# Frequency layer: where in ScalarE's step the pair two steps ahead is normalised

## The chip, the cores and the metric

The kernel runs on one core of one Trainium2 chip. The metric is the device time of one execution in microseconds (us). Before the change it is 6837.97 us, the median of three runs (6835.13 to 6840.24). TensorE, VectorE, ScalarE and GpSimd are written PE, DVE, ACT and POOL in the profile; SyncE (SP) issues DMAs here, and so does ScalarE's queue (ACTq).

## The reference, cut to what matters

Four residual layers follow each other on x of shape (32, 16, 256, 256). Each normalises x by groups of channels, puts the result through some 3x3 convolution, and adds it to x. The change is in the third layer, which works on row spectra:

```python
X = jnp.fft.rfftn(x, axes=(-2, -1), norm='backward')
Yr = _rconv(Xr, wr) - _rconv(Xi, wi) + b_real[:, None, None]
Yi = _rconv(Xr, wi) + _rconv(Xi, wr) + b_imag[:, None, None]
return jnp.fft.irfftn(lax.complex(Yr, Yi), axes=(-2, -1), norm='backward')
...
x = x + _L2_conv_ref(_gn(x), L2_conv_w_real, L2_conv_w_imag, L2_conv_b_real, L2_conv_b_imag)
```

The kernel computes it with a discrete Fourier transform along a row (a matmul), a mixing of channels and neighbouring rows whose weights depend on the frequency group (a matmul), and an inverse transform along the row (a matmul). Every matmul operand is held as two float16 parts, high and low, and three passes (high by high, high by low, low by high) give nearly float32 precision.

## The kernel before, in words

`network` runs two direct convolutions, then `frequency_layer` (from 3.40 to 5.93 ms of the profiled span), then a quantised convolution. `frequency_layer` goes over T = 32 samples; a sample has 16 pairs of row blocks (PAIRS = 16), so 512 pairs in all. Four samples make one turn of a hardware loop (N = 64 steps): the last seven turns begin at a loop head on every engine, and the last turn stands unrolled behind the loop. Each engine has a `step(u, k)` that works on several pairs at different stages; `stage(fn, u, k, lag, ...)` calls `fn` for the pair that lies `lag` steps behind k.

One pair j passes through these stages, with the engine and the line of each:

- load, SP L1071: two DMAs of 128 KB into one of eight slots `fl_xs`. The slot is free when DVE has done the results of pair j-8 (L1343), and SP waits for that. SP's step is: transpose of pair k-4, then load of pair k.
- normalise, ACT L1241: `fl_xn`, 128x512 float32. It waits for the load and for the fold of pair j-2.
- fold, POOL L1281: two instructions, sums and differences of mirrored columns, into `fl_sd`.
- high, ACT L1197: the float16 high part into `fl_xp`, once the fold of j has been done and the transpose of pair j-2 has landed.
- low, POOL L1287: the low part. POOL's step is: fold of pair k, then low part of pair k-1, so the fold of j+1 stands ahead of the low part of j.
- transpose, SP L1077: a DMA transpose into `fl_xt`, once the low part is done.
- transform, PE L1107: 24 matmuls into `fl_pd`. They wait for the transpose of j and for DVE's low part of the spectra of pair j-1 (`z_low`).
- spectra, ACT L1202 (high part) then DVE L1314 (low part), into `fl_z`.
- mixing, PE L1122: 48 matmuls into `fl_pm`; then ACT L1209 (high) and DVE L1314 (low) into `fl_yt`.
- inverse, PE L1137 and L1141: 14 matmuls into `fl_pi`; then DVE: results L1343, and L1348 to L1350 for statistics.
- store, ACTq L1217: two DMAs of 256 KB, every second pair.

PE's step is: transform of k-2, mixing of k-3, inverse of k-4. DVE's step is: spectra k-2, mixed k-3, results k-4. Once per sample, in three steps that follow each other, `edges` brings in the rows at the image's border: in its first step ACT copies `ut` (L1223), waits for four PE matmuls (L1152), and makes `fl_u` and `fl_zu` (L1225 to L1230), all ahead of its high part; the second and third step have one part each behind the spectra and behind the mixed (L1233, L1236).

ACT's step, lines 1249 to 1261, is what the change rewrites. `normalise` stands in it for the pair two steps ahead (k+2), and nothing else in the step depends on it. ScalarE takes its instructions in the order in which they stand, so a wait in front of one holds all that stands behind it; issuing a DMA from ACTq can lie beside an instruction that ScalarE is still at. The order before is: edge part 0, high (k), normalise (k+2), spectra (k-2), edge part 1, mixed (k-3), edge part 2, store (k-5, where odd).

Of the kernel before, what the change touches and what calls it, by code (L numbers as in the profile page):

```python
# [189 lines left out]
def stage(fn, u, k, lag, first, n):  # L190

    if 0 <= k - lag < n:
        fn(u, k - lag)
    elif k < lag and not first:
        fn(u - 1, k - lag + n)
# [794 lines left out]
def frequency_layer(nc, gate, x, y, par, paru, uoff, sums, mix, edge, bias_w, agg, high, low, t_):  # L990
# [10 lines left out]
    LOT, N = 4, 4 * PAIRS  # L1001

    def sample(u, k):
        return u * LOT + k // PAIRS

    def each(fn):
        return lambda u, k: fn(sample(u, k), k % PAIRS)

    def within(k, last):
        return k < N and not (last and k >= N - PAIRS)  # L1010
    with ExitStack() as ctx:
        def sb(n, shape, dt=F32):
            return ctx.enter_context(nc.sbuf_tensor(f"fl_{n}", shape, dt))
# [15 lines left out]
        cpq, cpq_high, first = sb("cpq", [128, 2 * W], F16), sb("cpq_high", [128, W], F16), sb("first", [128, W], F16)  # L1029
# [154 lines left out]
        def _(act):  # L1184
# [36 lines left out]
            def edges(t, part):  # L1221
                if part == 0:
                    nc.scalar.activation(ut[:], sums[:, t, :], ACT.Copy).then_inc(edge_copy, 1)  # L1223
                    hold(act, edge_product, 3 * t + 1, gate)
                    nc.scalar.activation(u48[:], ps_c[0:48, 0:W], ACT.Copy, scale=paru[0:48, t, 1:2]  # L1225
                                         ).then_inc(edge_copy, 1)
                    hold(act, edge_copy, 5 * t + 2, gate)
                    nc.scalar.activation(zu[0:48, 1:2], u48[:, 0:1], ACT.Identity, bias=uoff[0:48, bass.ds(t, 1)])
                    nc.scalar.activation(zu[0:48, 2:NK], u48[:, 1:NK - 1], ACT.Copy)
                    nc.scalar.activation(zu[64:112, 2:NK + 1], u48[:, NK - 1:W], ACT.Copy).then_inc(edge_copy, 1)  # L1230
                elif part == 1:
                    act.wait_ge(edge_product, 3 * t + 2)
                    nc.scalar.activation(du[:], ps_c[:, W:2 * W], ACT.Copy).then_inc(edge_copy, 1)  # L1233
                else:
                    act.wait_ge(edge_product, 3 * t + 3)
                    nc.scalar.activation(cpq_high[:], ps_c[:, 0:W], ACT.Copy).then_inc(edge_copy, 1)  # L1236
# [7 lines left out]
            def edge_part(u, k, first, last, part):  # L1244
                if first and k == part:
                    edges(0, part)
                elif within(k, last) and k % PAIRS == AHEAD + part:
                    edges(sample(u, k) + 1, part)

            def step(u, k, first, last):  # L1250
                edge_part(u, k, first, last, 0)
                stage(each(high), u, k, 0, first, N)
                if k + 2 < N:
                    each(normalise)(u, k + 2)
                elif not last:
                    each(normalise)(u + 1, k + 2 - N)
                stage(each(spectra), u, k, 2, first, N)
                edge_part(u, k, first, last, 1)
                stage(each(mixed), u, k, 3, first, N)
                edge_part(u, k, first, last, 2)  # L1260
                stage(each(store), u, k, 5, first, N)

            normalise(0, 0)
            normalise(0, 1)
            body = steps(step, 5, N, lambda u: None)
            with act.Fori(0, T // LOT - 1) as u:
                body(u, False)
# [409 lines left out]
```

## Time and profile before

| what | value |
|---|---|
| median of three runs | 6837.97 us (6835.13 to 6840.24) |
| profiled execution, its own time | 6834.27 us |
| its span | 6832.5 us |
| mean granted TensorE clock | 0.971 |
| PE busy over the span | 6128.1 us (90%) |
| DVE busy | 5285.5 us (77%) |
| ACT busy | 3636.9 us (53%) |
| POOL busy | 2379.3 us (35%) |

The profile comes from one execution. Of the idle time ahead of an instruction it says what ended it (`<-`). PE is the matmuls, PEld the weight loads beside them, SPq and ACTq the queues on which DMAs are issued. A DMA row's duration is that of its issue; the transfer lands later.

### The profile page before, as it was taken

The page shows a single profiled execution, that of the slowest core. Times are in us where ns is not written, and L with a number is a line of the kernel's source. Part 1 is how long each engine was busy: PE and PEld are TensorE (multiplying, and loading weights), DVE is VectorE, ACT ScalarE, POOL GpSimd, SP SyncE. Part 2 cuts the span into 40 slices and gives each one's busy share as a digit, 9 for nine tenths or more (in the row PEclk, how much of TensorE's full clock was granted, in tenths as well). Part 3 has the DMA queues.
Part 4 walks back from the last instruction along what each step waited for, and adds up shares of the span by engine and source line. Part 5 has one row for each costly group of instructions (what it writes and reads, how often), then busy time and mean ns, then how long its engine had stood idle before and what let it go on. Part 6 is the DMA issues. An engine that isn't in the chain of part 4 may idle for free. (4 is left out here: it accounts for less than half of the span.)

```text
span 6832.5 us, 182269 instructions
## 1 busy us (share of the span) xinstructions
PE 6128.1 (90%) x63538; PEld 3842.0 (56%) x63602; DVE 5285.5 (77%) x7748; ACT 3636.9 (53%) x5338; POOL 2379.3 (35%) x2204
## 2 busy tenths in 40 slices
PE   5999999996999999997199999999999999788888
PEld 2444444443444444443088888888888888633333
DVE  5899998985666666665787878787878788799998
ACT  5666666643444444442255555555545555377777
POOL 2000000001000000000355555555545555499999
PEclk9999999998999999998599999999999999899999
DMA  5666666655666666663177878887877788699998
GB/s 174 219 219 218 219 219 217 216 177 171 203 198 202 198 201 203 198 201 121 32 164 158 168 159 166 158 168 158 166 155 167 159 165 166 151 327 332 332 331 306
DMA packets 1011934, 1343.00 MB, mean 197 GB/s; under 512 B 652781, under 2 KB 658159, under 8 KB 1010927
## 3 DMA queue, kind: packets, MB, share of 16 engines
q1 hardware_dynamic: 861806, 897.60, 50.9%
q10 hardware_dynamic: 149504, 437.14, 19.5%
q8 instruction: 386, 6.32, 0.4%
q14 instruction: 238, 1.94, 0.1%
HBM read 543.31 MB, written 536.87 MB: 158 GB/s over the span
## 5 line engine op out<-in xcount | busy, mean ns | idle before, releaser
L514 PE MATMUL c_ps<-c_xp,c_wt 128*128 128x512 f16 (+1 forms) x9216 | 2180.9, 382 | 144.5 <-DMA c_hp<-c_xp 73.8
L514 PEld LDWEIGHTS c_ps<-c_xp,c_wt 128*128 128x128 f16 x9216 | 894.0, 98 | 1241.5 <-issue 182.8
L1122 PE MATMUL fl_pm<-mix,fl_z 128*128 128x128 f16 (+1 forms) x24576 | 1143.7, 207 | 3.2 <-issue 3.2
L1122 PEld LDWEIGHTS fl_pm<-mix,fl_z 128*128 128x128 f16 x24576 | 1088.1, 99 | 60.5 <-issue 16.9
L758 DVE SCALAR_TENSOR_TENSOR c_ys<-c_ps,c_xs 128x512 f32<-128x512 f32 x1024 | 684.1, 686 | 533.7 <-PE c_ps L522 532.9
L1287 POOL TENSOR_TENSOR fl_xp<-fl_sd,fl_xp 128x512 f16<-128x512 f32 x512 | 594.7, 1162 | 881.5 <-ACT fl_xp L1197 880.7
L1554 POOL TENSOR_TENSOR qc_ys<-qc_ys,qc_xs 128x512 f32<-128x512 f32 x512 | 851.4, 1700 | 16.5 <-ACT qc_ys L1532 16.4
L522 PE MATMUL c_ps<-c_hp,c_wt 96*128 96x512 f16 (+1 forms) x3072 | 844.0, 383 | 0.0
L1281 POOL TENSOR_TENSOR fl_sd<-fl_xn 128x256 f32<-128x256 f32 x1024 | 724.5, 729 | 327.6 <-ACT fl_xn L1241 256.1
L1137 PE MATMUL fl_pi<-fl_idft,fl_yt 128*128 128x256 f16 x6144 | 814.4, 273 | 0.0
L740 DVE TENSOR_TENSOR c_xp<-c_xf,c_xp 128x1024 f16<-128x1024 f32 x512 | 624.7, 1220 | 185.3 <-ACT c_xp L604 135.5
L985 POOL TENSOR_TENSOR mix<-fw_total,mix 128x1536 f32 x16 | 51.7, 3229 | 1745.8 <-ACT mix L976 1745.8
L764 DVE BATCH_NORM_STATS2 c_stats<-c_ys 128x6 f32<-128x512 f32 x1024 | 653.4, 680 | 0.0
L1137 PEld LDWEIGHTS fl_pi<-fl_idft,fl_yt 128*128 128x128 f16 x6144 | 567.0, 98 | 59.5 <-DVE fl_yt L1314 0.2
L601 ACT ACTIVATE c_xf<-c_xs,par 128x1024 f32<-128x1024 f32 x256 | 317.6, 1241 | 530.2 <-DVE c_ys L758 244.2
L1241 ACT ACTIVATE fl_xn<-fl_xs,pars 128x512 f32<-128x512 f32 x512 | 413.7, 808 | 321.0 <-DMA fl_xs<-x 311.1
L1584 PE MATMUL qc_ps<-qc_xq,base3h 128*128 128x510 bf16 (+1 forms) x1504 | 413.8, 383 | 179.4 <-DMA qc_hq<-qc_xq 142.7
L1209 ACT ACTIVATE fl_yt<-fl_pm 128x512 f16<-128x512 f32 x512 | 304.6, 595 | 443.3 <-PE fl_pm L1122 442.4
L1107 PE MATMUL fl_pd<-fl_dft,fl_xt 128*64 128x129 f16 x12288 | 450.7, 222 | 92.7 <-DVE fl_z L1314 46.0
L1314 DVE SCALAR_TENSOR_TENSOR fl_z<-fl_pd,fl_z 128x516 f16<-128x516 f32 x512 | 353.9, 691 | 224.3 <-ACT fl_z L1202 205.5
L1314 DVE SCALAR_TENSOR_TENSOR fl_yt<-fl_pm,fl_yt 128x512 f16<-128x512 f32 x512 | 352.8, 689 | 189.8 <-ACT fl_yt L1209 185.0
L1532 ACT ACTIVATE qc_ys<-qc_ps,out_bias,out_scale 128x512 f32<-128x512 f32 x512 | 396.6, 776 | 184.2 <-PE qc_ps L1588 176.2
(169 smaller groups left out, 8078.5 us busy)
## 6 DMA issues: line engine op xcount, KB each, us to landing
x<-c_ys ACTq DMA_DIRECT2D x512, 512.0 KB, 4.0
c_xs<-in_x SPq DMA_DIRECT2D x256, 512.0 KB, 4.3
c_xs<-x SPq DMA_DIRECT2D x256, 512.0 KB, 4.2
fl_xs<-x SPq DMA_DIRECT2D x1024, 128.0 KB, 3.1
x<-fl_ys ACTq DMA_DIRECT2D x512, 256.0 KB, 4.0
qc_xs<-x SPq DMA_DIRECT2D x256, 512.0 KB, 5.2
out<-qc_ys SPq DMA_DIRECT2D x256, 512.0 KB, 4.3
c_hp<-c_xp SPq DMA_DIRECT2D x1024, 32.5 KB, 2.4
```

Source lines behind the costliest of these rows:

```text
L514: nc.tensor.matmul(ps[i % BANKS][:, :, to], wt[:, we, w, :], xp[:, d, slot, 2 * j:2 * j + 2, frm], start=s == 1 and n == 0, stop=False)
L522: last = nc.tensor.matmul(ps[i % BANKS][:, :, to], wt[0:96, we, 3 + s, :], hp[0:96, e, at:at + 2, frm], start=False, stop=s == 2)
L740: last = nc.vector.tensor_tensor(xp[:, 1, slot, :, data], xf[:, k % 2], xp[:, 0, slot, :, data], ALU.subtract)
L758: nc.vector.scalar_tensor_tensor(out=out, in0=ps[(2 * k + j) % BANKS][:], scalar=1.0 / (XSCALE * WSCALE), in1=xs[:, x_slot(e, q), 2 * j:2 ...
L764: nc.vector.bn_stats(stats[:, e, 2 * p + j, :], ys[:, slot, 2 * j:2 * j + 2, :]).then_inc(stats_done, 1)
L1107: last = nc.tensor.matmul(ps_d[64 * ri:64 * ri + 64, b, NK * h:NK * h + NK], xt[:, k % 2, d, b, ri, 64 * h:64 * h + 64], dft16[:, w, ri, : ...
L1122: last = nc.tensor.matmul(bank[:, i0:i1, h, :], z[:, k % 2, d, b, h, shift:shift + 128], mix[:, w, g, 64 * c0:64 * c1], start=shift == 1 a ...
L1137: nc.tensor.matmul(to, yt[:, k % 2, d, b, i, :], idft16[:, w, i, :], start=i == 0 and n == 0, stop=False)
L1281: last = nc.gpsimd.tensor_tensor(sd[:, k % 2, :, f], xn[:, k % 2, :, 0:128], xn[:, k % 2, :, 255:127:-1], op)
L1287: nc.gpsimd.tensor_tensor(xp[:, k % 2, 1], sd[:, k % 2], xp[:, k % 2, 0], ALU.subtract).then_inc(x_low, 1)
L1314: return nc.vector.scalar_tensor_tensor(out=parts[1], in0=src, scalar=scale, in1=parts[0], op0=ALU.mult, op1=ALU.subtract)
L1554: nc.gpsimd.tensor_tensor(to, to, xs[:, k, 2 * j:2 * j + 2, :], ALU.add).then_inc(added, 1)
```

## The change

ScalarE's `normalise` of the pair k+2 moves from behind the high part to the end of the step, behind the high parts of the spectra and of the mixing's result and behind the edge parts 1 and 2, and ahead of the store. No instruction is added or removed, and no other engine's program is touched.

```diff
             def step(u, k, first, last):
                 edge_part(u, k, first, last, 0)
                 stage(each(high), u, k, 0, first, N)
+                stage(each(spectra), u, k, 2, first, N)
+                edge_part(u, k, first, last, 1)
+                stage(each(mixed), u, k, 3, first, N)
+                edge_part(u, k, first, last, 2)
                 if k + 2 < N:
                     each(normalise)(u, k + 2)
                 elif not last:
                     each(normalise)(u + 1, k + 2 - N)
-                stage(each(spectra), u, k, 2, first, N)
-                edge_part(u, k, first, last, 1)
-                stage(each(mixed), u, k, 3, first, N)
-                edge_part(u, k, first, last, 2)
                 stage(each(store), u, k, 5, first, N)
```

## Rows read from the trace of the kernel before

**Rows 1.** The page, part 1: busy us (share of the span) and instructions.

```profile
PE 6128.1 (90%) x63538; PEld 3842.0 (56%) x63602; DVE 5285.5 (77%) x7748; ACT 3636.9 (53%) x5338; POOL 2379.3 (35%) x2204
```

**Rows 2.** Windows: stretch, its us, busy PE PEld DVE ACT POOL, PEclk, DMA share, GB/s.

```profile
3413.00:5945.00 2532.00, 2416.64 (x44422) 2156.57 (x44419) 2012.52 (x3256) 1300.54 (x2252) 1302.54 (x1519) 0.99 0.79 161
```

**Rows 3.** Waits, 3390 to 5945 us: who waited for whom; total us, times, longest.

```profile
ACT fl_xn L1241 <- DMA fl_xs<-x: 311.1, 236, 4.0
...
PE fl_pd L1107 <- DVE fl_z L1314: 46.0, 65, 2.4
...
PE fl_pd L1107 <- issue: 23.7, 6, 5.7
PE fl_pd L1107 <- DMA fl_xt<-fl_xp: 21.5, 29, 2.5
```

**Rows 4.** Timeline of a step without edges: start, us, engine, line [idle before].

```profile
4503.68 0.88 PE L1107 MATMUL fl_pd<-fl_dft,fl_xt 128*64 128x129 f16 x24
...
4505.69 0.81 ACT L1241 ACTIVATE fl_xn<-fl_xs,pars 128x512 f32<-128x512 f32 x1 [2.31 <-DMA fl_xs<-x]
...
4506.19 1.92 SPq L1077 DMA_TRANSPOSE fl_xt<-fl_xp  x1
4506.40 0.58 ACT L1202 ACTIVATE fl_z<-fl_pd 128x516 f16<-128x516 f32 x1
...
4507.02 0.70 DVE L1314 SCALAR_TENSOR_TENSOR fl_z<-fl_pd,fl_z 128x516 f16<-128x516 f32 x1 [0.63 <-ACT fl_z L1202]
...
4508.16 0.88 PE L1107 MATMUL fl_pd<-fl_dft,fl_xt 128*64 128x129 f16 x24
```

**Rows 5.** Timelines of ACT, DVE and PE in a first edge step.

```profile
4534.81 0.80 ACT L1241 ACTIVATE fl_xn<-fl_xs,pars 128x512 f32<-128x512 f32 x1
...
4535.51 0.58 ACT L1202 ACTIVATE fl_z<-fl_pd 128x516 f16<-128x516 f32 x1
...
4536.13 0.70 DVE L1314 SCALAR_TENSOR_TENSOR fl_z<-fl_pd,fl_z 128x516 f16<-128x516 f32 x1 [2.61 <-ACT fl_z L1202]
...
4536.97 0.88 PE L1107 MATMUL fl_pd<-fl_dft,fl_xt 128*64 128x129 f16 x24 [0.75 <-DVE fl_z L1314]
```

**Rows 6.** Timeline around a load that lands late.

```profile
5595.68 0.81 ACT L1241 ACTIVATE fl_xn<-fl_xs,pars 128x512 f32<-128x512 f32 x1 [2.66 <-DMA fl_xs<-x]
...
5597.86 0.88 PE L1107 MATMUL fl_pd<-fl_dft,fl_xt 128*64 128x129 f16 x24 [0.90 <-DVE fl_z L1314]
```

**Rows 7.** Timeline behind ACT's loop head.

```profile
4367.27 0.80 ACT L1241 ACTIVATE fl_xn<-fl_xs,pars 128x512 f32<-128x512 f32 x1
...
4369.34 0.88 PE L1107 MATMUL fl_pd<-fl_dft,fl_xt 128*64 128x129 f16 x24 [1.60 <-DVE fl_z L1314]
```

**Rows 8.** Timeline around a transpose that lands late.

```profile
4250.26 0.88 PE L1107 MATMUL fl_pd<-fl_dft,fl_xt 128*64 128x129 f16 x24
...
4253.32 0.60 ACT L1209 ACTIVATE fl_yt<-fl_pm 128x512 f16<-128x512 f32 x1 [1.07 <-PE fl_pm L1122]
...
4254.61 1.16 POOL L1287 TENSOR_TENSOR fl_xp<-fl_sd,fl_xp 128x512 f16<-128x512 f32 x1 [0.62 <-ACT fl_xp L1197]
...
4256.14 1.32 SPq L1071 DMA_DIRECT2D fl_xs<-x  x2
4256.26 0.81 ACT L1241 ACTIVATE fl_xn<-fl_xs,pars 128x512 f32<-128x512 f32 x1 [1.83 <-DMA fl_xs<-x]
...
4257.35 1.41 POOL L1281 TENSOR_TENSOR fl_sd<-fl_xn 128x256 f32<-128x256 f32 x2 [1.58 <-ACT fl_xn L1241]
...
4257.67 1.26 SPq L1077 DMA_TRANSPOSE fl_xt<-fl_xp  x1
...
4258.01 1.27 ACTq L1217 DMA_DIRECT2D x<-fl_ys  x2
...
4264.98 0.88 PE L1107 MATMUL fl_pd<-fl_dft,fl_xt 128*64 128x129 f16 x24 [1.21 <-DMA fl_xt<-fl_xp]
```

**Rows 9.** All 512 transposes of line 1077, from issue to landing.

```profile
DMA to landing us min/median/max: 3.0/4.1/7.7
```

## The prediction
> **What bounds the kernel now.** I read the page's busy times first: PE is at work for 6128.1 us, 90% of the span [rows 1]. ScalarE at 53% is bound by nothing of its own, so the change can only pay where ScalarE is late for someone. The second view is the layer's own stretch: of 2532.0 us PE is busy for 2416.64, DVE for 2012.52, ACT for 1300.54, at a granted clock of 0.99 (the 2.4 GHz level), with the DMA engines 0.79 busy [rows 2]. So 115 us, 1.7% of the kernel, is all that any reordering here could give back, and PE's idle time is the only currency. The third view says what ends it: ahead of the transform (L1107) PE waits 46.0 us in 65 places for DVE's low part of the spectra, 21.5 us in 29 places for a transpose, and 23.7 us in 6 places for "issue", which are PE's own loop heads [rows 3]. The transform is where all stages meet. The rest of the 115 us is small gaps and slow issue after those heads; I give none of it to the change.
>
> The fourth view is one plain step. Transforms start at 4503.68 and 4508.16 us: a step is 4.48 us, all PE work. ScalarE's normalise waits 2.31 us for its load, until 4505.69; the spectra's high part, whose transform ended at 4504.56, stands behind it and starts at 4506.40; DVE's low part runs 4507.02 to 4507.72, and the next transform needs it at 4508.16 [rows 4]. It holds by 0.44 us. ScalarE's normalise waits so in 236 of 512 steps, 311.1 us in all [rows 3]; most of that is absorbed, and the 46.0 us are what is not.
>
> **The change part by part.** It adds and removes nothing, and moves one instruction of 0.81 us past two (in three steps of sixteen, past an edge part too). No DMA is moved past another: the store keeps its place behind all of them.
>
> *The spectra leave normalise's shadow.* Between the starts of normalise and spectra lie 0.70 us (4534.81 and 4535.51) [rows 5], plus normalise's wait for its load where it has one. Three kinds of places:
>
> First, the step with edge part 0, once per sample from 0 to 30. ScalarE has waited for the edge products and comes late to its high part; normalise then takes 0.70 us ahead of the spectra, and the transform waits 0.75 us for DVE, starting at 4536.97 [rows 5]. With the spectra at 4534.81, DVE's part starts at 4535.43 instead of 4536.13 and the transform at 4536.27. DVE is idle there for 2.61 us, so it takes the gain. 28 of these waits are 0.75 us long and the last three 0.57: 28 x 0.70 + 3 x 0.57 = 21.3 us.
>
> Second, late loads. One row: normalise is held until 5595.68, by 2.66 us, and the transform then waits 0.90 us for the spectra [rows 6]. Third, ScalarE's loop heads: normalise at 4367.27 comes ahead of the spectra, and the transform waits 1.60 us [rows 7]; there only 0.70 can be had, since the high part in front stays. The two kinds share what is left of the 46.0 us: 46.0 - 22.7 = 23.3 us in 34 places (the 31 edge steps hold 28 x 0.75 + 3 x 0.57 = 22.7). I followed these 34: in some DVE itself is late, from the sample's statistics, or a transpose is due 0.1 us later anyway. I take 13 us; the ends are 6 and 20.
>
> *Normalise comes later, and with it fold, low part and transpose.* This is the cost. Take the step of [rows 8] and count from its transform at 4250.26. Now: mixed starts at +3.06, the high part follows it, the low part runs +4.35 to +5.51; SP is busy issuing a load until 4257.46, and so the transpose is issued at +7.41. In a plainer step SP is free sooner and issues it at +6.99 (4506.19 against a transform at 4499.20, one step ahead of the first row) [rows 4]. After: mixed at +3.06, normalise about 0.5 behind its start at +3.56, ending +4.37; the fold starts 0.28 later, as it does between 4257.07 and 4257.35, and takes 1.41: +6.06. The low part stands behind that fold in POOL's order, so it is held: 0.18 + 1.16 more, +7.40; the transpose goes out at +7.6. Steps with a store end at the same place, since the fold is again what comes last. The low part is 1.9 us later, but SP's load covers most: the transpose itself is 0.2 to 0.6 us later.
>
> Its transform starts three steps on, at +13.44. That leaves 13.44 - 7.6 = 5.8 us for a transfer with a median of 4.1 and a longest of 7.7 us [rows 9], where it had 6.0 to 6.4. Of the 29 late transposes [rows 3] those already held by SP gain nothing; about half get 0.4 us later, 6 us. I add as many again that are just in time now and late by 0.2 to 0.3 then: 4 us. Behind the loop heads two transforms come together with fewer microseconds in hand, 7 x 0.4 = 3 us. Together 13 us; the ends are 5 (only half of the present late ones move) and 50 (the rival below).
>
> *Normalise's own wait.* It moves some 2 to 3 us back against a load whose issue does not move, so nearly all of the 311.1 us should go; the cover is real, because the store behind it now starts beside it. The layer's first steps fill about 1 us sooner (spectra of the first pair no longer wait for the fifth load).
>
> Sum: -21.3 - 13 - 1 + 13 = -22.3. I shade it to -20, for what is earlier in time but meets a transpose. 6834.27 - 20 = 6814 on the profiled execution's scale. That execution is 3.7 us under the median of the three runs, and 0.9 below the lowest; going half of the way towards the median gives **6816 us**, 0.3% below 6838.
>
> *A rule against the change.* The row first: the one transpose shown late was issued at 4257.67, 0.34 us ahead of two stores at 4258.01, and landed only just before 4264.98, 7.2 us on, against a median of 4.1 [rows 8, 9]. After the change each transpose of a step with a store goes out at +7.6, about 0.2 us ahead of stores at +7.8. The Trainium skill, "DMA: Bandwidth & Descriptors", section "Queues, rings and completion order", says that each DMA engine takes turns between the queues that have work, a packet at a time. By that rule a transpose that used to be half done when the stores arrive would share the engines from its start. The rule gives no time here, and the sum goes by rows.
>
> **The rivals.**
>
> *A. Forecast, 0.60:* the wait for DVE shrinks, transposes get a little later.
>
> *B. Transposes collide with the stores and become the bound, 0.16.* Place: the transform of even pairs, about 190 of the 512 outside the edge steps. Price: a late transpose costs 21.5 / 29 = 0.74 us at present. The gain of 35.3 us is used up when (35.3 + 21.5) / 0.74 = 77 of them are late. If half of the 190 are, 95 x 0.74 = 70, less 21.5 is 49 us more waiting, net +14: 6850; in the worst reading above (7.6 + 7.2 - 13.44 = 1.4 us each in 60 steps, 84 us, 62 more) it is +27: 6863. For it: [rows 8], and DMA 0.79 busy. Against it: the transfer's median of 4.1 us leaves 1.7 us, and in steps without a store nothing collides.
>
> *C. Only half of the gain arrives, 0.20.* The transform freed from the spectra meets the transpose or DVE's own lateness, or 45 transposes are late: -5 to -13 us, 6825 to 6833. For it: at some of the 34 places the transpose is due right behind; DVE has 2012 us of work in 2532.
>
> *D. The transposes do not get later at all, 0.04.* ScalarE's steps run more evenly without load waits, loads find freer queues, and the present 21.5 us shrink by a third: -35.3 - 7, about 42 in all: 6794.
>
> That the change does not do what it says is hardly possible: the waits of L1241 for loads must fall. It could only be empty, and the edge steps' 21.3 us need nothing but order.
>
> **How the numbers follow.** A measurement of this kernel can tell about 0.2%, 14 us, from no change. A covers 6797 to 6824 and B and C reach above it. 8 in 10 lie between 6798 and 6845: above, it cuts B's worst half; below, it holds nearly all of A and leaves out D. Faster by over 0.2%: A without its upper edge, D, and a little of C, 0.64. Within 0.2%: most of C, the mild B, A's edge, 0.23. Slower by over 0.2%: B at about +14 or more, 0.13.
>
> **What would show it.** Right: the wait of L1241 for its load falls from 311 to under 60 us; PE's wait for DVE's spectra falls from 46.0 to about 12 us; the wait of 0.75 us at the first edge step [rows 5] is 0.05 or gone; the low part ends at about +7.4 in every plain step; PE's wait for a transpose rises from 21.5 to 30 to 40 us. PE's loop-head waits stay near 24. Wrong: a wait for the transpose above 60 us (B), a median landing of the transposes above 5 us, or a new wait of PE for `fl_yt` or of ScalarE's high part for the fold.

## The result, and the profile after

| | before | after |
|---|---|---|
| median of four runs each | 6837.73 us | 6789.12 us (6786.33 to 6792.04) |
| ratio | | 0.9929, 95% interval 0.9912 to 0.9946 |
| profiled execution, its own time | 6834.27 us | 6788.73 us |
| its span | 6832.5 us | 6786.9 us |
| mean granted clock | 0.971 | 0.971 |

The kernel is 48.6 us faster, 0.7%, where 20 to 22 us were forecast and 6798 us was the low end of the range. The sign was right, and so were two of the three main terms; the cost that was set against them did not come, and the result lies outside the range.

The page of after, part 1, answers to [rows 1]:

```profile
PE 6129.3 (90%) x63602; PEld 3839.8 (57%) x63602; DVE 5286.7 (78%) x7748; ACT 3638.7 (54%) x5338; POOL 2365.5 (35%) x2204
```

The work is the same and the idle time is less. In the two profiled executions `frequency_layer` takes 2547.8 and then 2506.8 us (from its first instruction to its last): 41.0 of the 45.5 us lie there. Another 4.2 us lie ahead of it, where no instruction was changed; over the ten kernels of this study, all with that same front part, it took 3371 to 3377 us, so these 4 us are within its scatter. The rest of this text speaks of the layer.

The waits in the layer's stretch after (who waited for whom: us in total, times, longest us) answer to [rows 3]:

```profile
POOL fl_sd L1281 <- ACT fl_xn L1241: 1025.9, 503, 9.6
...
PE fl_pd L1107 <- issue: 27.7, 6, 5.0
...
PE fl_pd L1107 <- DMA fl_xt<-fl_xp: 17.3, 27, 2.5
...
PE fl_pd L1107 <- DVE fl_z L1314: 8.4, 12, 1.5
...
ACT fl_xn L1241 <- DMA fl_xs<-x: 0.3, 1, 0.3
```

Four things are to be seen. ScalarE's wait for loads has gone, from 311.1 us to 0.3. PE's wait for the spectra fell from 46.0 to 8.4 us, and its waits from 65 to 12. GpSimd now waits for normalise at 503 of the 512 folds, 1025.9 us in all, as the chain of the prediction says; what that costs can only show at the transposes. And PE's wait for transposes, which should have grown by 13 us, fell from 21.5 to 17.3.

The edge step of [rows 5], the same pair, in the timeline of after:

```profile
4511.47 0.63 ACT L1197 ACTIVATE fl_xp<-fl_sd 128x512 f16<-128x512 f32 x1
...
4512.01 0.58 ACT L1202 ACTIVATE fl_z<-fl_pd 128x516 f16<-128x516 f32 x1
...
4512.62 0.70 DVE L1314 SCALAR_TENSOR_TENSOR fl_z<-fl_pd,fl_z 128x516 f16<-128x516 f32 x1 [1.91 <-ACT fl_z L1202]
4512.96 0.81 ACT L1241 ACTIVATE fl_xn<-fl_xs,pars 128x512 f32<-128x512 f32 x1
...
4513.47 0.88 PE L1107 MATMUL fl_pd<-fl_dft,fl_xt 128*64 128x129 f16 x24
```

The spectra follow the high part by 0.54 us, normalise comes 0.95 us behind them, and the transform has no idle time in front of it. It starts 5.47 us behind the one before (4508.00); it was 6.16.

The pair whose transpose was late in [rows 8], in the timeline of after:

```profile
4231.30 0.88 PE L1107 MATMUL fl_pd<-fl_dft,fl_xt 128*64 128x129 f16 x24
...
4234.86 0.81 ACT L1241 ACTIVATE fl_xn<-fl_xs,pars 128x512 f32<-128x512 f32 x1
...
4235.94 1.42 POOL L1281 TENSOR_TENSOR fl_sd<-fl_xn 128x256 f32<-128x256 f32 x2 [1.94 <-ACT fl_xn L1241]
...
4237.19 1.33 SPq L1071 DMA_DIRECT2D fl_xs<-x  x2
4237.31 1.16 POOL L1287 TENSOR_TENSOR fl_xp<-fl_sd,fl_xp 128x512 f16<-128x512 f32 x1
4238.72 1.26 SPq L1077 DMA_TRANSPOSE fl_xt<-fl_xp  x1
...
4239.26 0.55 ACTq L1217 DMA_DIRECT2D x<-fl_ys  x1
...
4244.75 0.88 PE L1107 MATMUL fl_pd<-fl_dft,fl_xt 128*64 128x129 f16 x24
```

Counted from its transform, normalise starts at +3.56 and the fold at +4.64, as forecast. The low part starts at +6.01 and ends at +7.17, 0.23 us sooner than forecast, since it follows the fold without the 0.18 us that I had put between them. SP is at its load until +7.22, so the transpose goes out at +7.42, and was +7.41 before. The store goes out at +7.96 instead of +7.75. So this transpose leaves at the same place as before, and yet it lands in time: it was in flight for 7.19 us before and for 5.84 us after, and its transform (4244.75) no longer waits.

### The profile page after: what moved, and what is told of

It reads as the page before. It is cut to its first block and busy times, and to the rows that moved or that the text cites. A ratio compares the mean times of both kernels' runs of the same rounds, so it can differ in the third digit from the quotient of the medians.

```text
span 6786.9 us, 182333 instructions
## 1 busy us (share of the span) xinstructions
PE 6129.3 (90%) x63602; PEld 3839.8 (57%) x63602; DVE 5286.7 (78%) x7748; ACT 3638.7 (54%) x5338; POOL 2365.5 (35%) x2204
## 5 line engine op out<-in xcount | busy, mean ns | idle before, releaser
L1554 POOL TENSOR_TENSOR qc_ys<-qc_ys,qc_xs 128x512 f32<-128x512 f32 x512 | 851.9, 1702 | 15.8 <-ACT qc_ys L1532 15.7
L1107 PE MATMUL fl_pd<-fl_dft,fl_xt 128*64 128x129 f16 x12288 | 452.2, 223 | 56.2 <-issue 27.7
L522 PEld LDWEIGHTS c_ps<-c_hp,c_wt 96*128 96x128 f16 x3072 | 280.4, 98 | 362.3 <-issue 60.2
L1107 PEld LDWEIGHTS fl_pd<-fl_dft,fl_xt 128*64 128x64 f16 x12288 | 369.2, 110 | 169.8 <-issue 135.3
```

Source lines behind the costliest of these rows:

```text
L522: last = nc.tensor.matmul(ps[i % BANKS][:, :, to], wt[0:96, we, 3 + s, :], hp[0:96, e, at:at + 2, frm], start=False, stop=s == 2)
L1107: last = nc.tensor.matmul(ps_d[64 * ri:64 * ri + 64, b, NK * h:NK * h + NK], xt[:, k % 2, d, b, ri, 64 * h:64 * h + 64], dft16[:, w, ri, : ...
L1554: nc.gpsimd.tensor_tensor(to, to, xs[:, k, 2 * j:2 * j + 2, :], ALU.add).then_inc(added, 1)
```

## The experiments

The table sorts the time from the first of the 512 transforms to the last, from their starts in each trace. A plain step takes 4.48 us at its fastest; what a step takes over the fastest of its kind is put down to its place. A step belongs to the pair whose transform opens it. "Edge" is the step with edge part 0, "fill" the first five steps of the layer, "heads" the first five steps of each of the seven turns that follow (64 steps each, the last one unrolled); PE's own loop head falls into the second of them. Each row comes from one profiled execution. us against before:

| kernel | all | edge | heads | other steps | fill | run medians against before |
|---|---|---|---|---|---|---|
| the change | -41.6 | -21.6 | -3.3 | -15.8 | -0.9 | -48.6 |
| e1 edge steps alone | -18.7 | -21.8 | +1.2 | +0.8 | +1.1 | -19.1 |
| e2 all but edge steps | -21.1 | -0.1 | -2.1 | -18.6 | -0.3 | -27.0 |
| e3 one pair ahead | +149.2 | +0.1 | +1.7 | +147.9 | -0.5 | +147.0 |
| e4 low part first | -25.6 | -17.2 | -3.3 | -4.8 | -0.3 | -31.4 |

And the transposes, outside edge steps and heads (90th in 100: nine in ten are at or under it; flight: from issue to landing). Times are counted from the transform three steps ahead; "even" pairs are those whose step has a store:

| kernel | low part ends, even/odd | transpose issued, even/odd (median) | even issued, 90th in 100 | even flight, median/90th in 100 | PE's wait for them (view of waits) |
|---|---|---|---|---|---|
| before | 5.52 / 6.69 | 7.05 / 7.34 | 7.80 | 4.95 / 6.45 | 21.5, 29 times |
| the change | 7.17 / 7.17 | 7.34 / 7.35 | 7.80 | 4.85 / 5.72 | 17.3, 27 |
| e1 | 5.51 / 6.69 | 7.09 / 7.29 | 7.87 | 4.81 / 6.38 | 23.6, 29 |
| e2 | 7.17 / 7.17 | 7.34 / 7.35 | 7.71 | 4.87 / 5.80 | 13.4, 25 |
| e3 | 8.59 / 8.86 | 8.89 / 9.03 | 10.81 | 5.58 / 7.26 | 158.7, 130 |
| e4 | 6.21 / 6.92 | 7.05 / 7.31 | 7.68 | 4.72 / 5.69 | 26.4, 25 |

**e1 and e2: the change in two halves.**

```diff
+                edged = within(k, last) and k % PAIRS == AHEAD
-                if k + 2 < N:
+                if not edged and k + 2 < N:
                     each(normalise)(u, k + 2)
-                elif not last:
+                elif not edged and not last:
                     each(normalise)(u + 1, k + 2 - N)
...
                 edge_part(u, k, first, last, 2)
+                if edged and k + 2 < N:
+                    each(normalise)(u, k + 2)
+                elif edged and not last:
+                    each(normalise)(u + 1, k + 2 - N)
```

That is e1; in e2 `edged` and `not edged` change places.

> Normalise stands at the end of ScalarE's step only in the 31 steps with edge part 0; everywhere else it stays where it was before. Theory S (the spectra stand in normalise's shadow): the wait of PE for the spectra behind each edge step goes, 0.70 us each: the kernel is 20 to 23 us faster than before, about 6816. ScalarE's waits for loads stay near 311 us. Rival N (a part of the 49 us comes from outside the layer, or from chance in the DMA traffic): no clear split, anything between 5 and 45.

Measured: 6817.36 us (6812.27 to 6823.06) against 6836.44, ratio 0.9971 (0.9959 to 0.9984). That is 19.1 us, just under the 20 to 23 that were expected; the edge steps of the trace give 21.8.

> The complement: normalise at the end of ScalarE's step everywhere but in the 31 steps with edge part 0. Theory S: 49 less 21 to 22, so 20 to 27 us faster than before, about 6814; the wait of 0.75 us stays at each first edge step, and ScalarE's waits for loads are nearly gone. Rival T (later transposes cost about 13 us and are paid for by something larger): the same sum, but PE's wait for transposes is above 30 us here.

Measured: 6809.42 us (6806.79 to 6816.96), ratio 0.9957 (0.9940 to 0.9973). The halves add up: -18.7 and -21.1 make -39.8 of -41.6. In the trace of e1 ScalarE still waits 344.0 us for loads, and PE's wait for the spectra has gone at the edge steps alone, 24.6 us being left elsewhere. In e2 ScalarE waits 0.2 us for loads, and 22.9 of the 33.4 us that PE waits for the spectra are at the edge steps. The waits of e1, then of e2:

```profile
ACT fl_xn L1241 <- DMA fl_xs<-x: 344.0, 255, 3.3
...
PE fl_pd L1107 <- DVE fl_z L1319: 24.6, 32, 2.3
```

```profile
PE fl_pd L1107 <- DVE fl_z L1319: 33.4, 44, 1.8
...
PE fl_pd L1107 <- DMA fl_xt<-fl_xp: 13.4, 25, 2.5
```

So theory S holds for the edge steps in both. Rival T expected PE to wait over 30 us for transposes in e2, and it waits 13.4. Nor did theory S foresee that this wait would fall (from 21.5 us).

**e3: the load wait taken away without the order.**

```diff
-                if k + 2 < N:
-                    each(normalise)(u, k + 2)
+                if k + 1 < N:
+                    each(normalise)(u, k + 1)
                 elif not last:
-                    each(normalise)(u + 1, k + 2 - N)
+                    each(normalise)(u + 1, k + 1 - N)
...
-            normalise(0, 1)
```

> Order of before, but ScalarE normalises the pair one step ahead (k+1) instead of two, so the load has 4.48 us more and the spectra still stand behind normalise. This takes the load wait away and leaves the order. If what was gained outside the edge steps came from ScalarE no longer waiting for loads ahead of the spectra: 12 to 20 us faster than before (about 6820), edge steps unchanged at 0.75 us of wait each, low parts ending at about +8 from their step's transform instead of +5.5 and transposes issued at +8.2. Rival T (later transposes cost): with transposes 1 us later than before it is no faster than before or slower, 6835 to 6860, and PE's wait for transposes goes above 45 us.

Measured: 6983.48 us (6979.84 to 6993.17), ratio 1.0214 (1.0197 to 1.0231). Both numbers that I gave were far off. What it does show is the price of a late transpose. The low part ends 1.4 to 1.7 us later still than in the change, the transposes go out at +8.9 to +9.0, and PE waits 158.7 us for them. One of them in the timeline:

```profile
4488.36 1.84 SPq L1077 DMA_TRANSPOSE fl_xt<-fl_xp  x1
...
4496.88 0.53 PE L1107 MATMUL fl_pd<-fl_dft,fl_xt 128*64 128x129 f16 x12 [3.50 <-DMA fl_xt<-fl_xp]
```

The transpose issued at 4488.36 was in flight for 8.4 us. So the room is real, and it ends soon behind the place that the change takes. The run doesn't tell what the load wait alone was worth, since the cost covers it.

**e4: transposes earlier again, normalise at the end.**

```diff
-                stage(each(fold), u, k, 0, first, N)
                 stage(each(low_part), u, k, 1, first, N)
+                stage(each(fold), u, k, 0, first, N)
```

> The changed kernel, with GpSimd's low part ahead of the next fold in its step, so that the low part no longer waits for the late normalise and fold. The low part should end at about +6.3 instead of +7.2 and the transpose go out at +7.0 instead of +7.34. Rival T (the later transpose costs about 13 us in the changed kernel): 8 to 15 us faster than the changed kernel, about 6778. Theory S (the transposes have room, the shift costs next to nothing): within 5 us of the changed kernel, 6784 to 6792.

Measured: 6805.02 us (6801.05 to 6806.20), ratio 0.9946 (0.9930 to 0.9963). That is 16 us slower than the change, outside of what either theory gave. The low part does end sooner, and even transposes do go out at +7.05 again. It gains nothing: outside the first six steps of the later turns PE waits 11.2 us for transposes, in the change 11.6. Most of what it loses is in the sixth step of six turns, just behind the five that the table counts as heads (so it stands under "other steps" there). The fold now stands behind a low part that is itself late:

```profile
4672.09 1.15 POOL L1287 TENSOR_TENSOR fl_xp<-fl_sd,fl_xp 128x512 f16<-128x512 f32 x1 [12.32 <-ACT fl_xp L1197]
...
4673.20 1.42 POOL L1281 TENSOR_TENSOR fl_sd<-fl_xn 128x256 f32<-128x256 f32 x2
...
4674.75 0.63 ACT L1197 ACTIVATE fl_xp<-fl_sd 128x512 f16<-128x512 f32 x1 [1.15 <-POOL fl_sd L1281]
...
4675.55 1.16 POOL L1287 TENSOR_TENSOR fl_xp<-fl_sd,fl_xp 128x512 f16<-128x512 f32 x1 [0.93 <-ACT fl_xp L1197]
...
4676.89 1.88 SPq L1077 DMA_TRANSPOSE fl_xt<-fl_xp  x1
...
4684.56 0.65 PE L1107 MATMUL fl_pd<-fl_dft,fl_xt 128*64 128x129 f16 x16 [2.34 <-DMA fl_xt<-fl_xp]
```

ScalarE's high part waits for the fold, the low part for the high part, the transpose goes out at 4676.89, and its transform (4684.56) waits for it. The six steps of this kind take 14.4 us over the plain 4.48 us each, in the change 4.0. The later issue is the smaller part of that: these six transposes leave 0.4 us later than in the change, on average, and are in flight for 7.6 us instead of 6.2; why they fly longer was not tested. Three edge steps right behind them are 1.5 us longer as well, 4.4 us; these I did not trace to a wait. Rival T's 8 to 15 us are refuted: a transpose that leaves 0.3 us sooner is worth nothing here in the plain steps.

**g1 to g4: without transposition.** Line 1077 is a plain DMA of the same 256 KB, so the spectra are those of untransposed data. It lands after 2.7 us in the median instead of 4.1. The orders are those of before (g1), of the change (g2), of e1 (g3), and one with normalise between the spectra and the mixed (g4):

```diff
-                sp.dma_start_transpose(xt[:, k % 2].rearrange("p l b f m -> p (l b f) m"),
-                                       xp[:, k % 2].rearrange("p l b f m -> p (l b f m)")
+                sp.dma_start(xt[:, k % 2].rearrange("p l b f m -> p (l b f m)"),
+                             xp[:, k % 2].rearrange("p l b f m -> p (l b f m)")
```

> Leaves out the transposition: each transpose of line 1077 is a plain DMA of the same 256 KB, in the order of before. It is the base for the next three. If a plain copy lands in under 4 us and keeps the DMA engines less busy, PE's waits for it (20.8 us before) are gone, and ScalarE's load waits (236 of them, 311 us) shrink: 10 to 40 us faster than before.

> Leaves out the transposition in the same way, in the order of the changed kernel. Theory S (order against the spectra, not the transposes): against the base with plain copies the layer is 21 to 22 us shorter through the edge steps, whatever the copies do, plus what PE still waited for late spectra elsewhere in the base (up to 14 us if the loads are as late as with transposes, near 0 if they are in time). Rival D (the changed order mainly smooths the DMA traffic of the transposes): the gain is under 15 us once no transpose is in the way.

> Leaves out the transposition; normalise at the end in the 31 steps with edge part 0 alone. Theory S: 21 to 22 us shorter in the layer than the base with plain copies, PE's two transforms around edge part 0 are 5.46 us apart instead of 6.16. Rival D: less than half of that.

> Leaves out the transposition; normalise between the spectra and the mixed. The spectra are out of its shadow here too, and only the mixed stand behind it. Theory S (what counts is that normalise is not ahead of the spectra): within 5 us of the changed order with plain copies. If a late load that holds the mixed costs as much as one that holds the spectra: 5 to 15 us slower than it.

The run medians are 6795.25, 6766.49, 6772.98 and 6768.93 us, beside 6842.09 for the kernel before on that chip. So g1 is 46.8 us faster than before, more than the 10 to 40 expected; its layer is 32 us shorter in the trace. Against g1 the medians give -28.8, -22.3 and -26.3 us. From the traces, us against g1, sorted as above:

| kernel | all | edge | heads | other steps | fill |
|---|---|---|---|---|---|
| g2, order of the change | -34.5 | -21.7 | -12.9 | -0.9 | +1.0 |
| g3, edge steps alone | -21.8 | -21.9 | 0.0 | 0.0 | +0.1 |
| g4, between | -30.7 | -21.7 | -8.0 | +0.8 | -1.9 |

The waits in g1 and then g2:

```profile
ACT fl_xn L1241 <- DMA fl_xs<-x: 184.1, 198, 2.3
...
PE fl_pd L1107 <- DVE fl_z L1314: 41.2, 47, 2.4
```

```profile
PE fl_pd L1107 <- DVE fl_z L1314: 10.5, 14, 1.6
...
PE fl_pd L1107 <- DMA fl_xt<-fl_xp: 2.8, 2, 1.6
```

The edge steps give their 21.7 us with transposes or without, in all three orders that free the spectra: that part is order alone, and rival D is out as the main cause. In the other steps the change gives 0.9 us here and 15.8 with transposes. In g1 ScalarE still waits for 198 loads, but never for more than 2.3 us, and its steps absorb that. In the real kernel PE's wait for the spectra in these steps falls by 7.0 us (9.2 to 2.2) and its wait for transposes by 6.5 (17.9 to 11.4), and both need the transposes' traffic: loads that are very late (up to 4.0 us in [rows 3]), and late transposes. So for a part of the gain rival D's thought, smoother DMA traffic, is not out; runs without transposes can't test it.

At the heads it is the reverse: 12.9 us here against 3.3. PE's wait for the spectra falls in both (12.7 to 8.3 here, 12.4 to 6.2 with transposes). The difference lies for the most part in PE's waits at its own loop heads, the row "issue": they fall from 20.9 to 18.4 us here and rise from 23.7 to 27.7 in the change; waits for transposes add 2.1 us there. No run shows why the loop heads move.

g4 is within 4 us of g2, in the trace and in the medians: what matters is that normalise is not ahead of the spectra, and a late load ahead of the mixed (ScalarE waited for 7, 5.2 us in all) costs nothing that these runs can tell. With transposes that order has no result. Nor has the changed kernel with the low part held back, by 0.9 or 1.7 us, with one more GpSimd instruction whose result nobody reads; that would have given the price of a late transpose alone, and it stays unmeasured.

## Why the prediction was right or wrong

*Edge steps: right.* Forecast -21.3, measured -21.6 in the change, -21.8 in e1 alone, -21.7 without transposes. The step's 5.47 us is what the 0.70 us between two starts [rows 5] gave.

*Late loads and loop heads: right in size.* Forecast 13 of the 23.3 us that were left of PE's wait for the spectra. The view fell to 8.4 us where "about 12" was named, so 14.9 went, of them 6.2 at the heads. But not all of that reached the time: "PE's loop-head waits stay near 24" was wrong, they rose to 27.7 us (28.7 in e2, 27.8 in e4, 24.3 in e1). The forecast has no term for that.

*Later transposes: the step that failed.* Forecast +13, "the ends are 5 and 50"; PE's wait for them fell by 4.2. That is 17 of the 19 us by which the sum of -22.3 missed the layer's 41.0. My bounds for the term were 5 to 50, so it could not come out as a gain. The chain that I worked out was right to 0.3 us, and a part of the term did come: I had put 3 us on the transforms behind the loop heads, and in the first six steps of the later turns PE's wait for transposes went from nothing to 5.8 us. Everywhere else I had put 10 us more waiting, and it fell from 21.5 to 11.6. It is 11.6, 9.2 and 11.2 us in the three kernels with normalise at the end in the plain steps (the change, e2, e4), and 21.5 and 22.2 in the two where it stayed (before, e1).

What was wrong in the sum is this. First, the shift was charged to transposes that don't move: of the 21 late ones before (outside heads and fill), 20 had left at +7.4 us or later, and all 21 between 1.3 and 2.7 us behind their low part, right after SP had issued a load. I wrote that those held by SP gain nothing, and still let half of the late ones get 0.4 us later. In the median even transposes moved by 0.29 us, odd ones by 0.01, and the latest tenth not at all (7.80 and 7.80). Second, I held the stores in time ("about 0.2 us ahead of stores at +7.8"). They stand behind normalise and moved from +7.69 to +7.89 in the median, so the gap from an even transpose to its store went from 0.69 to 0.55 us, not to 0.2. A transpose was never "half done" when the stores came, neither before nor after. Third, I kept the flight times as they were. The median of even ones did stay (4.95, 4.85; the 4.1 of the prediction is that of all 512), but the slowest tenth fell from 6.45 to 5.72 us. Of 136 even ones 25 flew for over 6 us before and 25 in e1; 9 in the change, 8 in e2 and 8 in e4, whether they left at +7.05 or at +7.34. So the shorter flights go with ScalarE's order and not with when the transposes leave.

Two things come with that order: the stores leave later, and the load waits are gone. Only g4 has one without the other, and only with plain DMAs. There the load waits shrank to 5.2 us and the stores stayed at +7.69, and the even copies flew for 3.11 us on average, as in g1 (3.12). In g2, with the stores at +7.89, it was 2.84. That points to the stores, but the copies left later in g2 too, and with transposes no run separates the two: the cause of the shorter flights stays open.

*The prediction's rival D* (transposes not later at all, their waits a third shorter, 6794) is nearly what happened: the median did move, but the waits shrank by a fifth. I gave it 0.04 and let the range end above it, at 6798, and shaded the sum by 2 us away from it.

*The run medians* moved by 48.6 us and the layer by 41.0: 4.2 us lie ahead of the layer in this pair of profiles, and the rest is between executions. Nothing shown gives these 7.6 us to the change.

*The rule of the Trainium skill* ("DMA: Bandwidth & Descriptors", "Queues, rings and completion order": each DMA engine takes turns between its queues, by packets) is neither borne out nor refuted here, as nothing shown here goes down to packets. What was drawn from it did not come: an even transpose met its store 0.55 us behind its issue instead of 0.69, and its slow flights became fewer. That a transpose can be in flight for 8.4 us is what e3 shows, at an issue of +8.5.

*Rival B* (transposes collide and become the bound) has its place, but further on: 130 waits of 1.2 us at an issue of +8.9, 27 of 0.6 us at +7.34.

## What to carry to other kernels

In an engine's step, put what has slack behind what the bounding engine waits for next: an instruction that waits for a load gives its lateness to everything behind it, and even without a wait it gives its own 0.7 us where the engine comes late. When a change makes a transfer leave later, don't charge the median shift to all of them: look at whether the late ones move at all (here their issue was held by another DMA), and at what moves along with them. Then look for the edge by pushing further, as e3 did: 0.3 us later cost nothing in the plain steps, and with an issue 1.8 us later PE waited 137 us more.

## What the runs showed that I had not expected

- In e3 the late transposes of even pairs also fly longer: 5.58 us in the median and 7.26 in the slowest tenth at an issue of +8.9, against 4.95 and 6.45 at +7.05. The odd ones, whose step has no store, fly shorter at +9.0 than at +7.3: 3.64 against 4.24 us in the median.
- With a plain DMA of 256 KB in place of the transpose of 256 KB (2.7 against 4.1 us in flight), the layer is 32 us shorter in the order of before, and PE's wait for it falls from 29 waits to one.
- In the step shown above, GpSimd's low part starts as the fold ends (4237.31 against 4235.94 + 1.42), with no gap; its other operand, the high part, was ready before.
